# Routed experts in a two-layer decoder: sorted rows that carry x, probability and token number, finished tiles scattered into the output, three weight buffers, spread rows

## What was changed

The sorted rows become 260 numbers wide: the normed x, x itself, the probability, the token number, and two unused. Cleared places hold zeros and a token number beyond the last token. The loop uses three buffers for rows and weights. VectorE takes a tile's result two tiles after its weights were copied (one before), multiplies it by the probability and adds x from the sorted row in that one operation. GpSimd scatters each finished tile by its token numbers straight into the output, with a bounds check that drops the places of no token. The second list and the gathers behind the loop are gone. In the attention blocks the rows of one load go to every third partition instead of adjacent ones, for queries and keys alike.

```diff
+RW = 2 * D + 4
...
-                            row = 24 * n if first == (0 if x == "q" else n) else 24 * (n + 1) - 8 * n
-                            sp.dma_start(into[g % 2][row:row + 8 * count, :, :].rearrange("p h t -> p (h t)"),
+                            i = 0 if first == (0 if x == "q" else n) else PARTS - n
+                            row = PARTS * HD * i + n
+                            sp.dma_start(into[g % 2][row:row + PARTS * HD * count:PARTS, :, :].rearrange("p h t -> p (h t)"),
...
-        zero = sc.sb("zero", [128, D], F32)
-        xs = [sc.sb(f"xs{i}", [128, GB, D], F32) for i in range(2)]
-        w1 = [sc.sb(f"w1_{i}", [128, FF], F32) for i in range(2)]
-        w2 = [sc.sb(f"w2_{i}", [128, FC, D], F32) for i in range(2)]
+        blank = sc.sb("blank", [128, RW], F32)
+        xs = [sc.sb(f"xs{i}", [128, GB, RW], F32) for i in range(3)]
+        dest = [sc.sb(f"dest{i}", [128, GB], I32) for i in range(3)]
+        w1 = [sc.sb(f"w1_{i}", [128, FF], F32) for i in range(3)]
+        w2 = [sc.sb(f"w2_{i}", [128, FC, D], F32) for i in range(3)]
...
-                    sp.dma_start(sorted_rows(scr_x, g), zero[:].unsqueeze(1).to_broadcast([128, GB, D])).then_inc(s["cleared"], 16)
+                    sp.dma_start(sorted_rows(scr_x, g), blank[:].unsqueeze(1).to_broadcast([128, GB, RW])).then_inc(s["cleared"], 16)
...
-                for g in range(NS + 2):
-                    if g < NS:
-                        need(sp, s["xs_turned"], g - 1)
-                        sp.dma_start(xs[g % 2][:], sorted_rows(scr_x, g)).then_inc(s[f"xs_in{g % 2}"], 16)
-                    if g >= 2:
-                        sp.wait_ge(s["y_taken"], GB * (g - 1))
-                        sp.dma_start(sorted_rows(scr_y, g - 2), ys[g % 2][:]).then_inc(s[f"y_out{g % 2}"], 16)
-                for g in range(NG):
-                    sp.wait_ge(s["added"], GB * (g + 1))
-                    sp.dma_start(ios.out[g * GB:(g + 1) * GB].rearrange("b t d -> t b d"), x_sb[:, g * GB:(g + 1) * GB, :])\
-                        .then_inc(ios.stored, 16)
-                sp.wait_ge(ios.stored, 16 * NG)
+                for g in range(NS):
+                    need(sp, s["xs_turned"], g - 2)
+                    need(sp, s["y_taken"], GB * (g - 2))
+                    sp.dma_start(xs[g % 3][:], sorted_rows(scr_x, g)).then_inc(s[f"xs_in{g % 3}"], 16)
+                for i in range(2):
+                    sp.wait_ge(s[f"y_out{i}"], 16 * TILES // 2)
...
+                    group = slice(g * GB, (g + 1) * GB)
+                    nc.scalar.copy(row[:, group, D:2 * D], x_sb[:, group, :]).then_inc(s["row_x"], 1)
...
+                nc.vector.tensor_copy(row[:, :, 2 * D], prob[:])
+                nc.vector.tensor_copy(row[:, :, 2 * D + 1], own["ids"][:]).then_inc(s["row_end"], 1)
...
-                for n in range(TILES + 1):
+                for n in range(TILES + 2):
                     if n < TILES:
                         e = dve.value_load(owner_i[0:1, n:n + 1], min_val=0, max_val=E - 1)
-                        need(dve, s["h_done"], n - 1)
-                        nc.vector.tensor_copy(w1[n % 2][:], w["up"][:, bass.ds(e, 1), :].rearrange("p o f -> p (o f)"))\
+                        need(dve, s["h_done"], n - 2)
+                        nc.vector.tensor_copy(w1[n % 3][:], w["up"][:, bass.ds(e, 1), :].rearrange("p o f -> p (o f)"))\
                             .then_inc(s["w1_ready"], 1)
-                        need(dve, s["y_done"], n - 1)
-                        nc.vector.tensor_copy(w2[n % 2][:], w["down"][:, bass.ds(e, 1), :, :].rearrange("p o c d -> p (o c) d"))\
+                        need(dve, s["y_done"], n - 2)
+                        nc.vector.tensor_copy(w2[n % 3][:], w["down"][:, bass.ds(e, 1), :, :].rearrange("p o c d -> p (o c) d"))\
                             .then_inc(s["w2_ready"], 1)
-                    if n:
-                        t = n - 1
+                    if n >= 2:
+                        t = n - 2
                         g = t // GB
                         dve.wait_ge(s["y_done"], t + 1)
                         if t % GB == 0:
-                            need(dve, s[f"y_out{g % 2}"], 16 * (g // 2))
-                        nc.vector.tensor_copy(ys[g % 2][:, t % GB, :], y_ps[t % 2][:]).then_inc(s["y_taken"], 1)
-                dve.wait_ge(s["prob_done"], 1)
-                for b in range(B):
-                    if b % GB == 0:
-                        dve.wait_ge(s[f"back{b // GB}"], 16 * GB)
-                    nc.vector.scalar_tensor_tensor(x_sb[:, b, :], xh[:, b, :], prob[:, b:b + 1], x_sb[:, b, :], ALU.mult, ALU.add)\
-                        .then_inc(s["added"], 1)
+                            dve.wait_ge(s[f"xs_in{g % 3}"], 16 * (g // 3 + 1))
+                            need(dve, s[f"y_out{g % 2}"], 16 * GB * (g // 2))
+                            nc.vector.tensor_copy(dest[g % 3][:], xs[g % 3][:, :, 2 * D + 1]).then_inc(s["dest_ready"], 1)
+                        nc.vector.scalar_tensor_tensor(ys[g % 2][:, t % GB, :], y_ps[t % 2][:], xs[g % 3][:, t % GB, 2 * D:2 * D + 1],
+                                                       xs[g % 3][:, t % GB, D:2 * D], ALU.mult, ALU.add).then_inc(s["y_taken"], 1)
...
                 for b in range(B):
-                    nc.gpsimd.indirect_dma_start(scr_x, bass.IndirectOffsetOnAxis(ap=pos_i[:, b:b + 1], axis=0), xh[:, b, :], None)\
+                    nc.gpsimd.indirect_dma_start(scr_x, bass.IndirectOffsetOnAxis(ap=pos_i[:, b:b + 1], axis=0), row[:, b, :], None)\
                         .then_inc(s["scattered"], 16)
-                pool.wait_ge(s["turned"], NG)
-                pool.wait_ge(s["scattered"], 16 * B)
+                for n in range(TILES):
+                    g, j = n // GB, n % GB
+                    pool.wait_ge(s["y_taken"], n + 1)
+                    nc.gpsimd.indirect_dma_start(out, bass.IndirectOffsetOnAxis(ap=dest[g % 3][:, j:j + 1], axis=0), ys[g % 2][:, j, :], None,
+                                                 bounds_check=B * S - 1, oob_is_err=False).then_inc(s[f"y_out{g % 2}"], 16)
                 for i in range(2):
-                    pool.wait_ge(s[f"y_out{i}"], 16 * (NS // 2))
-                for b in range(B):
-                    nc.gpsimd.indirect_dma_start(xh[:, b, :], None, scr_y, bass.IndirectOffsetOnAxis(ap=pos_i[:, b:b + 1], axis=0))\
-                        .then_inc(s[f"back{b // GB}"], 16)
+                    pool.wait_ge(s[f"y_out{i}"], 16 * TILES // 2)
```

More of the change, by code:

```diff
@@ L1356, in routed @@
         power = sc.sb("power", [128, B], F32)
-        xh = sc.sb("xh", [128, B, D], F32)
+        row = sc.sb("row", [128, B, RW], F32)
+        xh = row[:, :, 0:D]
         xT = [sc.sb(f"xT{i}", [128, GT], F32) for i in range(2)]
@@ L1388, in routed @@
         own = {}
-        for n in ("strict", "all_ones", "same", "earlier", "below", "slots"):
+        for n in ("strict", "all_ones", "same", "earlier", "below", "slots", "ids"):
             own[n] = sc.sb(n, list(ios.tables[n].shape), F32)
@@ L1392, in routed @@
         s = Signals(sc)
-        scr_x, scr_y = common["scr_x"], common["scr_y"]
+        scr_x, out = common["scr_x"], ios.out.rearrange("b t d -> (b t) d")
         NS = TILES // GB
@@ L1404, in _ @@
             def _(sp):
-                sp.wait_ge(s["zero_set"], 1)
+                sp.wait_ge(s["blank_set"], 1)
                 for g in range(NS):
-                    sp.dma_start(sorted_rows(scr_x, g), zero[:].unsqueeze(1).to_broadcast([128, GB, D])).then_inc(s["cleared"], 16)
+                    sp.dma_start(sorted_rows(scr_x, g), blank[:].unsqueeze(1).to_broadcast([128, GB, RW])).then_inc(s["cleared"], 16)
                 ios.start(sp)
                 sp.wait_ge(s["scattered"], 16 * B)
-                for g in range(NS + 2):
-                    if g < NS:
-                        need(sp, s["xs_turned"], g - 1)
-                        sp.dma_start(xs[g % 2][:], sorted_rows(scr_x, g)).then_inc(s[f"xs_in{g % 2}"], 16)
-                    if g >= 2:
-                        sp.wait_ge(s["y_taken"], GB * (g - 1))
-                        sp.dma_start(sorted_rows(scr_y, g - 2), ys[g % 2][:]).then_inc(s[f"y_out{g % 2}"], 16)
-                for g in range(NG):
-                    sp.wait_ge(s["added"], GB * (g + 1))
-                    sp.dma_start(ios.out[g * GB:(g + 1) * GB].rearrange("b t d -> t b d"), x_sb[:, g * GB:(g + 1) * GB, :])\
-                        .then_inc(ios.stored, 16)
-                sp.wait_ge(ios.stored, 16 * NG)
+                for g in range(NS):
[4 more added lines that the diff above has]
+                    sp.wait_ge(s[f"y_out{i}"], 16 * TILES // 2)
             @block.tensor
@@ L1440, in turn_sorted @@
                 def turn_sorted(g):
-                    pe.wait_ge(s[f"xs_in{g % 2}"], 16 * (g // 2 + 1))
+                    pe.wait_ge(s[f"xs_in{g % 3}"], 16 * (g // 3 + 1))
                     need(pe, s["xT_ready"], NG + g - 1)
```

(36 more changed lines are left out.)

## The program it belongs to

```python
def _L1_ffn_ref(hidden_states, Wr, br, W1, W2):     # B, S, H, FFN, E = 32, 128, 128, 512, 8
    x = hidden_states.reshape(-1, h)
    route = jax.nn.sigmoid(x @ Wr + br)
    max_prob = jnp.max(route, axis=1, keepdims=True)
    max_ind = jnp.argmax(route, axis=1)
    out = jnp.zeros_like(x)
    for e in range(n_experts):
        mask = (max_ind == e)[:, None].astype(x.dtype)
        y = jax.nn.gelu(x @ W1[e], approximate=False) @ W2[e]
        out = out + mask * y
    out = out * max_prob
    return out.reshape(b, s, h)
...
x = x + _L1_ffn_ref(_layernorm(x, axis=-1), L1_ffn_Wr, L1_ffn_br, L1_ffn_W1, L1_ffn_W2)
```

## Baseline

| | |
|---|---|
| time, median of 3 | 2230.16 us (2229.21 to 2236.41) |
| the profiled execution's own time | 2230.4 us |
| its span | 2228.6 us |
| TensorE busy over the span | 1825.0 us, 82% |
| VectorE busy | 1124.9 us, 50% |
| ScalarE busy | 1071.1 us, 48% |
| GpSimd busy | 628.4 us, 28% |
| routed experts: start to first scatter issue | 1959.3 to 1995.5 us |
| scatters, until the first sorted load is issued | 1995.5 to 2037.3 us |
| loop over the tiles | 2040.2 to 2180.2 us |
| gathers, add and store | 2180.2 to 2228.6 us |

### One profiled run, no edit

How to read it: one execution, slowest core, us unless ns; L and a number is a source line. 1 busy time by engine, 2 the same in 40 slices (tenths; PEclk the granted TensorE clock), 3 DMA queues, 4 the chain that set the end, 5 groups by cost and what they waited for, 6 DMA issues and landing times. The chain is left out here.

```text
span 2228.6 us, 46743 instructions
## 1 busy us (share of the span) xinstructions
PE 1825.0 (82%) x16918; PEld 1392.5 (62%) x16918; DVE 1124.9 (50%) x3130; ACT 1071.1 (48%) x2823; POOL 628.4 (28%) x779
## 2 busy tenths in 40 slices
PE   5999999995588879999999976999937999852660
PEld 3777677773467756777777754777715767642550
DVE  5788888885465542222222124555445766450332
ACT  5999999993344533333343423555413444411220
POOL 2666666665221200000000013233041322034005
PEclk9999999997699989999999987999968999956996
DMA  5000000001665510000000016555235554221112
GB/s 191 2 2 1 0 0 0 0 1 39 114 118 104 109 24 1 1 1 0 0 0 0 1 76 121 99 103 98 40 65 108 98 111 93 34 64 53 39 29 80
DMA packets 58789, 112.44 MB, mean 50 GB/s; under 512 B 8133, under 2 KB 50158, under 8 KB 54510
## 3 DMA queue, kind: packets, MB, share of 16 engines
q1 hardware_dynamic: 56570, 105.95, 23.2%
q0 software_dynamic: 2048, 4.20, 0.6%
HBM read 81.76 MB, written 28.36 MB: 49 GB/s over the span
## 5 line engine op out<-in xcount | busy, mean ns | idle before, releaser
L1215 ACT ACTIVATE top_hT<-top_h_ps,L_ffn_b_sb 128x512 f32<-128x512 f32 x256 | 173.5, 687 | 224.6 <-PE top_h_ps L1153 224.1
L845 ACT ACTIVATE cross_eT<-cross_st_ps 128x512 f32<-128x512 f32 x256 | 153.5, 600 | 238.1 <-PE cross_st_ps L757 236.6
L934 DVE TENSOR_REDUCE cross_nm<-cross_sn_ps 128x4 f32<-128x512 f32 x256 | 172.1, 686 | 184.1 <-PE cross_sn_ps L736 183.3
L1162 PEld LDWEIGHTS top_y_ps<-down_sb,top_hT 128*128 128x128 f32 x2048 | 238.6, 192 | 30.1 <-issue 29.9
L1162 PE MATMUL top_y_ps<-down_sb,top_hT 128*128 128x128 f32 x2048 | 238.8, 275 | 0.0
L1153 PE MATMUL top_h_ps<-top_xT,up_sb 128*128 128x512 f32 x512 | 233.4, 599 | 0.0
L1324 DVE SCALAR_TENSOR_TENSOR top_acc<-top_y_ps,top_wt,top_acc 128x128 f32<-128x128 f32 x224 | 63.1, 345 | 310.5 <-PE top_y_ps L1162 310.5
L510 POOL TENSOR_TENSOR a_tw<-a_ex,a_rec 128x512 f32<-128x512 f32 x128 | 142.4, 1133 | 128.6 <-DVE a_rec L457 128.6
L421 DVE SCALAR_TENSOR_TENSOR a_qkv_i<-a_sg,a_qkv_ps 128x512 int32<-128x512 bf16 x192 | 125.1, 678 | 82.7 <-ACT a_sg L351 82.7
L755 PE MATMUL cross_st_ps<-cross_qT,cross_kT 75*128 75x128 bf16 x1024 | 157.7, 231 | 3.3 <-issue 2.2
L757 PE MATMUL cross_st_ps<-cross_mT,c_pick_sb 128*128 128x128 bf16 x1024 | 157.4, 230 | 0.0
(11 more groups left out here) (288 smaller groups left out, 4113.0 us busy)
## 6 DMA issues: line engine op xcount, KB each, us to landing
cross_qT<-scr_q SPq DMA_DIRECT2D x48, 384.0 KB
local_qT<-scr_q SPq DMA_DIRECT2D x24, 384.0 KB
cross_kT<-scr_k SPq DMA_DIRECT2D x32, 256.0 KB
scr_q<-cross_parts_q SPq DMA_DIRECT2D x16, 384.0 KB, 2.9
scr_k<-cross_parts_k SPq DMA_DIRECT2D x16, 384.0 KB, 9.2
cross_kT<-scr_k SPq DMA_DIRECT2D x16, 384.0 KB
up_sb<-in_L_ffn_W SPq DMA_DIRECT2D x2, 2048.0 KB, 8.0
down_sb<-in_L_ffn_W SPq DMA_DIRECT2D x2, 2048.0 KB, 12.4
```

Source lines behind the costliest of these rows:

```text
L845: nc.scalar.activation(eT[t % 2][:, 4 * c:4 * c + 4, :], st_ps[c % 2][:], ACT.Exp, scale=scale)\
L934: nc.vector.tensor_reduce(nm[:, 4 * c:4 * c + 4], sn_ps[c % 2][:], AX.X, ALU.max, negate=True)\
L1162: m = nc.tensor.matmul(y_ps[e % 2][:, b, :], hT[e % 2][:, c, b * S:(b + 1) * S], w["down"][:, e, c, :], start=(c == 0), stop=(c == FC - 1))
L1215: h = nc.scalar.activation(hT[e % 2][:, c, :], h_ps[c][:], ACT.Relu, bias=w["up_bias"][:, e, c:c + 1])
```

## Measured

Faster: a run takes 6.9% less time than it did.

The kernel after takes 2076.7 us (2074.0 to 2078.4), the one before 2229.7 us: a ratio of 0.9312, with a 95% interval of 0.9283 to 0.9340. That is 153 us less, where 78 were forecast.

A forecast was written before the change was run, and what follows sets the result against it. The prediction took a once-per-tile chain to pace the routed loop, with no engine as its bound. Its sum was 2230 - 35 (loop) - 43 (behind it) + 2 (wider rows) - 2 (attention) = 2152 us, range 2134 to 2180.

The forecast's parts named there:

- The attention stages are mostly busy on TensorE, so I allow 2 us of gain.: Attention blocks: spread rows change only how loads land, and TensorE is mostly busy there; 2 us of gain.
- The mechanism: Routed loop: no engine bounds it; a chain of weight copy, up, down, result copy paces it at about 3.4 us a tile.
- the pace of 2.5 us a tile: Routed loop at TensorE's 1.16 + 1.06 plus a quarter transpose: 100 us and some 3 of filling against 138, removing 35.
- the third weight buffer and the later take together: Routed loop: with both, weights of tile n+1 no longer wait for the down product of tile n-1.
- VectorE's work: Routed loop: some 1.6 us a tile, fitting with the gelu beside TensorE.
- Behind the loop 43 us go.: Stretch after the loop, 48.6 us: scatters of finished tiles fit under the loop and only the last stays; 43 us removed.
- The end: Behind the loop: last add 0.35, scatter 1.25, a landing like the 2.2 before and the end, together 5 us.
- Wider rows cost about 2 us.: Routed block: the 32 first scatters and the first load cost perhaps 2 us more.
- the slower kernel that the forecast named: GpSimd scatters growing to 2.5 us (first 32) and 4.6 us (40 in loop) pace it: about 2270 us; slower, chance 0.03.
- Clearing twice the bytes: Routed block: clearing doubles to 5.3 MB, takes 20 us at 275 GB/s and lies under the gating.

## Looking back

### Why the prediction missed the size

The direction was right; the measured gain of 153 us is twice the forecast of 78, and 2076.7 us lies below the range. The gain has two parts: 91 us from the new routed block (76 were forecast), whose loop got 56 us shorter and whose end 39, and 62 us from the spread of the rows in the attention blocks. That spread is the main cause of the miss. It was allowed 2 us and is worth 62: the kernel before with the spread rows alone took 2167.5 us against 2229.5.

- **"The attention stages are mostly busy on TensorE, so I allow 2 us of gain."** This step failed. Busy time over a block was read as the limit, and the waits ahead of the score products, nearly all at the start of a group of four sequences, were not looked at. In the first cross attention they came to 29.6 us in 7 waits before, and to 2.5 us with the spread rows alone. The loads of a group go to one of two buffers and are issued when TensorE is done with what that buffer held; they landed a few microseconds too late, and with the sooner landing the waits marked issue were 3.8 us in all in the kernel after. A wait of 3.7 us was followed by some 6 us at half the granted clock. That is how 2 to 4 us of landing per group became 45.8 us over eight groups: the first score product started 4.1 us sooner, TensorE was idle 25.2 us less behind it (48.7 to 23.5), and it was busy 16.5 us less with the same 2912 products (207.7 to 191.2), as its mean granted clock rose from 0.87 to 0.97. The local and second cross attention gained 7.4 and 9.1 us; the wait for their first group's rows fell by 4.9 and 6.7 us, from 14.8 to 9.9 and from 17.2 to 10.5. When two extra transfers per group made the key rows land later with the spread layout kept, the first cross attention got 29 us longer, 20.7 of them busy time at a lower clock. So it is the landing time, and not the layout as TensorE reads it.

- **Why spread rows land sooner** is shown in part. Loaded by themselves, the five key loads of a group took 14.2 us to adjacent partitions and 10.5 us to every third. A single load of 24 rows showed no gain (4.3 and 4.5 us), and three query loads in flight gained 0.7 us. For 32 rows, every second partition was no faster than adjacent (4.7 and 4.3 us), every fourth was (3.5 us), while 24 rows took 4.5 us to every fourth. A step between partitions therefore does not help by itself. Which of the five loads in flight hold each other up was not separated, so why they land sooner spread stays open.

- **The loop: a chain through VectorE's order, TensorE's pace once it is cut.** The mechanism was right and its size too small: 140.0 to 84.3 us, 56 us where 35 were forecast. The mis-sized term is the pace of 2.5 us a tile, added up from the recorded lengths 1.16 and 1.06 of an up and a down product. These overlap: in a stream the products start 0.89 us apart, 1.78 us a tile, and with the transpose and the wait for its copy four tiles take 8.1 us, 2.0 a tile. The chain itself is seen in the waits: 37.2 us for weight copies in the loop before, none after. The forecast named the third weight buffer and the later take together. The later take is what counts: with two buffers and only the later take the loop ran in 85.2 us. VectorE's work was put at 1.6 us a tile; the forecast's own row gives 36.35 us for some 35 tiles, about 1.0. That did not matter, as either is below TensorE's pace.

- **Behind the loop 43 us go.** 38.7 went (48.4 to 9.7 us). The end, with the last add, scatter and landing, was put at 5 us. These three came as priced: from the start of the last add at 2062.1 to the last landing at about 2065.8 us (worked out from SyncE's wait of 25.4 us for it) it is 3.7 us. What was missing is a wait of 6.1 us behind them, in which SyncE waits at the block's end for TensorE's sequencer and no engine is busy. In the kernel before this wait was 0.2 us, and with the new routed block alone it was 6.1 again. Why TensorE's sequencer gets there so late, with its last product done at 2062.1, stays open.

- **Wider rows cost about 2 us.** They cost 1.2, in the scatters and the first load. A scatter of 128 rows of 1040 bytes took GpSimd 0.96 us, as one of 512 bytes did, and a scatter in the loop, with the bounds check, 1.22 (median); so the slower kernel that the forecast named, with 2.5 and 4.6 us for them, did not come about. Clearing twice the bytes stayed under the gating (37.3 and 37.2 us).

The new routed block alone took 2138.8 us, 91 less than before; together with the 62 of the spread rows that is the whole change.

### What to carry to other kernels

A ring of loads that looks hidden because the engine is busy on average has to be read at the start of a round: if the engine waits there every time, the landing sets the pace, and a few microseconds of landing can bring more than themselves, since a wait can also cost clock (here 2 to 4 us of landing per group became 45.8 us over eight groups, with the mean granted clock at 0.87 instead of 0.97). A loop's floor is read from the distance between starts in an unbroken stream (0.89 us here), not from the recorded lengths of its instructions (1.06 and 1.16). Where an engine works in order, taking a result one step later can cut a chain that looks like a lack of buffers (140.0 to 85.2 us here, with two buffers).

### What the runs showed of the hardware that was not expected

- TensorE's granted clock fell from 1.00 to 0.50 in an idle stretch of 3.7 us between dense groups and stayed there for some 6 us of renewed work.
- A load with a step between partitions took SyncE 0.71 us to issue instead of 0.35 (medians of the query loads), and the set still landed sooner (by themselves three loads in 8.8 instead of 9.4 us, five in 10.5 instead of 14.2).
- Scatters into the output took GpSimd 1.22 us in the middle (median of 40) and 0.98 at the end of the loop, where VectorE copied no more weights; that the copies hold them up was not tried.
